# Graph attention edge stage: exponentials and node row read from PSUM, and VectorE's work around the first message product reordered

## The diff under test

The exponentials are written twice: first into a region of a PSUM bank, from which the four message products take them, then into the ring as before, where `main` reads them as the denominator columns; a new semaphore, `den_put`, lets `main` wait for the second write. The node row that the one-hots are compared with is copied once into the same bank and read from there. On VectorE two of the four sums of parts that followed the second product now precede the first, and the first group of one-hots, which preceded the first product, follows the other two sums.

```diff
@@ -711,7 +711,7 @@
         M0 = ps(ctx, "pB_M0")
         M1 = ps(ctx, "pB_M1")
 
-        names = """asc_ready main_done asT_done ad_summed scans_done sT_done zz_ready al_ready flags_ready eprep_done ex_done
+        names = """asc_ready main_done asT_done ad_summed scans_done sT_done zz_ready al_ready flags_ready eprep_done ex_done den_put
             msg_ready part_saved part_added cn_done place_steps nodes_ready apart_ready ohT_ready w1_saved h_turned ad_staged adE_done
             consts
             q_done qparts_ready qq_ready nd_done den_ready rden_ready fix_ready msgT_ready wm_done st_ready var_ready norm_steps
@@ -834,6 +834,8 @@
                 la.then_inc(S["asT_done"], 1)
 
             def main(b, u, g):
+                if g == 0:
+                    pe.wait_ge(S["den_put"], b + 1)
                 if g % 2 == 0:
                     pe.wait_ge(S["msg_ready"], b * BH + g // 2 + 1)
                 pe.wait_ge(S["part_saved"], b * B + (B + g - 1 if g < 2 else B + g - 2))
@@ -1003,7 +1005,8 @@
                     stage_logits(b + 1)
                     apart_from_nodes(b + 1, 1 - u, dst_next, 0)
                 act.wait_ge(S["eprep_done"], b + 1)
-                s.activation(ring[u][:, :, D:ROW], df[:], ACT.Exp).then_inc(S["ex_done"], 1)
+                s.activation(psC[:, 256:256 + BT * H].rearrange("p (t h) -> p t h", h=H), df[:], ACT.Exp).then_inc(S["ex_done"], 1)
+                s.activation(ring[u][:, :, D:ROW], df[:], ACT.Exp).then_inc(S["den_put"], 1)
                 if n is not None and u == 0:
 
                     act.wait_ge(S["nd_done"], n + 1)
@@ -1066,7 +1069,7 @@
                 if i == 0:
                     dve.wait_ge(S["place_steps"], b * 2 + 2)
                 q = slice(4 * i, 4 * i + 4)
-                d.tensor_tensor(oh[u][:, q, :], iota_d[:].unsqueeze(1).broadcast_to([128, 4, P1]),
+                d.tensor_tensor(oh[u][:, q, :], psC[:, 384:384 + P1].unsqueeze(1).broadcast_to([128, 4, P1]),
                                 dloc[:].rearrange("p g t -> p (g t)")[:, q].unsqueeze(2).broadcast_to([128, 4, P1]), ALU.is_equal)
 
             def windows(b, h):
@@ -1098,6 +1101,8 @@
             dve.wait_ge(S["consts"], 3)
             dve.wait_ge(rec_in[0], 16 * B)
             places(0, 0)
+            d.tensor_copy(psC[:, 384:384 + P1], iota_d[:]).then_inc(S["consts"], 1)
+            dve.wait_ge(S["consts"], 4)
             placed(0)
             for i in range(4):
                 onehots(0, 0, i)
@@ -1134,20 +1139,23 @@
                 d.tensor_tensor(df[:], zz[:, 0], zz[:, 1], ALU.subtract).then_inc(S["eprep_done"], 1)
                 dve.wait_ge(S["flags_ready"], b + 1)
                 d.tensor_tensor(ring[u][:, :, ROW:ROW + H], zz[:, 1], ring[u][:, :, MW - 1:MW].broadcast_to([128, BT, H]), ALU.mult)
-                if not last:
-                    onehots(b + 1, o, 0)
+                w = windows(b, 0)
+                for i in (4, 5):
+                    added(b, i, w)
 
                 def weigh(i):
                     if i == 0:
                         dve.wait_ge(S["ex_done"], b + 1)
                     q = slice(4 * i, 4 * i + 4)
-                    d.tensor_tensor(messages(u, q), messages(u, q), ring[u][:, q, D:ROW].unsqueeze(3).broadcast_to([128, 4, H, C]), ALU.mult).then_inc(S["msg_ready"], 1)
+                    d.tensor_tensor(messages(u, q), messages(u, q),
+                                    psC[:, 256 + 4 * i * H:256 + 4 * (i + 1) * H].rearrange("p (t h) -> p t h", h=H).unsqueeze(3).broadcast_to([128, 4, H, C]),
+                                    ALU.mult).then_inc(S["msg_ready"], 1)
                 weigh(0)
                 weigh(1)
-                w = windows(b, 0)
-                for i in range(4, 8):
+                for i in (6, 7):
                     added(b, i, w)
                 if not last:
+                    onehots(b + 1, o, 0)
                     onehots(b + 1, o, 1)
                 weigh(2)
                 if n is not None and u == 0:
```

## What the kernel has to compute

```python
ei = jnp.concatenate([edge_index, jnp.stack([loops, loops], axis=0)], axis=1)
src, dst = (ei[0], ei[1])
h = (x @ W).reshape(n, H, C)                       # n = 6250, H = 8, C = 32
a_src = jnp.sum(h * att_src, axis=-1)
a_dst = jnp.sum(h * att_dst, axis=-1)
alpha = jax.nn.leaky_relu(a_src[src] + a_dst[dst], NEG_SLOPE)
amax = jax.ops.segment_max(alpha, dst, num_segments=n)
ex = jnp.exp(alpha - amax[dst])
denom = jax.ops.segment_sum(ex, dst, num_segments=n)
coef = ex / (denom[dst] + 1e-16)
msg = h[src] * coef[:, :, None]
out = jax.ops.segment_sum(msg, dst, num_segments=n)
```

## Baseline

| what | before |
|---|---|
| median of 3 runs | 3,213.14 us (3,212.09 to 3,226.57) |
| the profiled execution | 3,220.16 us, its span 3,218.5 us |
| busy: TensorE, VectorE, ScalarE, GpSimd | 2,258.4, 2,124.3, 1,614.8, 2,156.8 us |
| mean granted TensorE clock | 0.851 |

### One profiled run, no edit

One profiled execution on the slowest core, in us unless ns is written; L12 is line 12 of the kernel. 1 busy time (PEld: TensorE's weight loads), 2 busy tenths in 40 slices (PEclk: granted clock), 3 DMA queues, 4 the chain that ended last, 5 costly groups with the idle time before them and its releaser, 6 DMA issues. The chain is left out here.

```text
span 3218.5 us, 61021 instructions
## 1 busy us (share of the span) xinstructions
PE 2258.4 (70%) x10014; PEld 1595.9 (50%) x10014; DVE 2124.3 (66%) x4721; ACT 1614.8 (50%) x4890; POOL 2156.8 (67%) x2148
## 2 busy tenths in 40 slices
PE   2777366776776767777677766776667666488879
PEld 1444145554554545555555545554555454355558
DVE  2666467666766767667666767676666766588834
ACT  1344155655555655556555655555555555156600
POOL 4544277777777777777777777777777777367700
PEclk8899578888889888888878888888888887699979
DMA  8433265556565666556556665566566656233217
GB/s 182 132 104 104 57 138 129 130 132 138 130 135 130 137 135 133 127 132 135 129 130 133 134 131 131 129 134 133 126 132 135 137 126 122 72 105 103 80 50 205
DMA packets 414866, 403.61 MB, mean 125 GB/s; under 512 B 166836, under 2 KB 357546, under 8 KB 414463
## 3 DMA queue, kind: packets, MB, share of 16 engines
q0 software_dynamic: 83728, 239.39, 34.1%
q1 hardware_dynamic: 311230, 138.06, 17.6%
q10 hardware_dynamic: 19630, 23.82, 2.3%
HBM read 342.68 MB, written 58.35 MB: 125 GB/s over the span
## 5 line engine op out<-in xcount | busy, mean ns | idle before, releaser
L799 POOL DMA_INDIRECT ring<-h_tab,recb x1664 | 1788.9, 1075 | 622.5 <-issue 483.9
L841 PE MATMUL pB_P<-ring,oh 128*126 128x273 f32 x3328 | 1076.5, 475 | 363.7 <-DVE ring L1144 363.7
L841 PEld LDWEIGHTS pB_P<-ring,oh 128*126 128x126 f32 x3328 | 735.1, 231 | 591.4 <-issue 388.9
L1144 DVE TENSOR_TENSOR ring<-ring 128x1024 f32<-128x1024 f32 x416 | 499.3, 1221 | 173.6 <-ACT ring L1006 167.9
L962 ACT ACTIVATE part<-pB_P 126x273 f32<-126x273 f32 x832 | 327.3, 397 | 453.9 <-PE pB_P L841 449.8
L1082 DVE TENSOR_TENSOR acc<-acc,part 125x273 f32 x836 | 370.5, 443 | 182.5 <-DVE acc L1082 101.7
L947 ACT ACTIVATE away<-dstb,nodes 125x256 bf16<-125x256 int16 x832 | 352.6, 495 | 15.9 <-DMA dstb<-dsti_d 15.9
L1069 DVE TENSOR_TENSOR oh<-iota_d,dloc 128x504 f32<-128x504 f32 x416 | 280.9, 676 | 0.0
L952 ACT ACTIVATE ohT<-away,epsc 125x1024 bf16<-125x1024 bf16 x208 | 236.5, 1137 | 0.1
L870 PE MATMUL pB_C<-ident,scb 64*128 64x64 f32 x208 | 46.0, 305 | 155.4 <-DVE scb L1116 155.4
L935 ACT ACTIVATE nodes<-wbneg 125x8 f32 (+1 forms) x104 | 21.7, 209 | 247.8 <-issue 247.8
(11 more groups left out here) (361 smaller groups left out, 3951.4 us busy)
## 6 DMA issues: line engine op xcount, KB each, us to landing
dstb<-dsti_d SPq DMA_DIRECT2D x832, 62.5 KB
ring<-h_tab,recb POOLq DMA_INDIRECT x1664
recb<-rec SPq DMA_DIRECT2D x832, 4.0 KB
penb<-pen SPq DMA_DIRECT2D x832, 8.0 KB
swT_d<-swT ACTq DMA_DIRECT2D x50, 250.0 KB, 2.5
swT<-swT_d SPq DMA_DIRECT2D x50, 250.0 KB, 3.0
node_d<-srow SPq DMA_DIRECT2D x50, 132.8 KB
ownc<-node_d SPq DMA_DIRECT2D x50, 132.8 KB
```

The costliest lines, as they stand in the source:

```text
L799: pool.indirect_dma_start(out=ring[u][:, g * T + t, 0:ROW], out_offset=None, in_=h_tab[:, :], in_offset=bass.IndirectOffsetOnAxis(ap=recs[ ...
L841: last = t_.matmul(psP[BANK[g]][0:P1, 0:MW], oh[u][:, g * T + t, :], ring[u][:, g * T + t, :], start=(t == 0), stop=(t == T - 1))
L1144: d.tensor_tensor(messages(u, q), messages(u, q), ring[u][:, q, D:ROW].unsqueeze(3).broadcast_to([128, 4, H, C]), ALU.mult).then_inc(S["ms ...
```

## A guess before measuring

The prediction took GpSimd's queue as nearly full (2,288 of 2,411 us), with VectorE's chain of waits nearly as long. Of 150 us from gathers and 60 us from the reorder it counted 110 us: 3,103 us, range 3,035 to 3,180.

## On the chip

The edit saved 2.8% of the run time.

The median fell from 3,212.6 to 3,124.1 us (four runs each; 3,113.3 to 3,138.4 after), a ratio of 0.972 with a 95% interval of 0.967 to 0.977: 88.5 us. The profiled execution after took 3,138.4 us, its span 3,136.7 us, at a mean granted TensorE clock of 0.853 (0.851 before).

What follows compares the result with a forecast made beforehand.

Steps and rivals of the forecast that it cites:

- The size of that term: Edge stage, GpSimd gathers held up by VectorE operations with both inputs in SBUF: 225 us excess, of which 150 us goes.
- The share: Products and one-hots, 780 us of VectorE's time against 370 us of sums, carry about two thirds of the gathers' excess.
- A PSUM operand at no cost to VectorE: VectorE: 512 elements with one input in PSUM took 679 ns, 504 with both in SBUF 676 ns.
- The reorder: VectorE, wait for the exponentials: two sums replace one one-hot group there, saving about 0.6 us per batch, 60 us in all.
- strongest argument against itself: Gathers only fill slack; register loads plus two sums delay the first product 0.5 us per batch: 3,265 us; slower given 0.11.
- The overlap: VectorE's chain of waits is nearly as long as GpSimd's queue, so of 150 + 60 us only 110 us count.
- The extra activation: The added activation was claimed to be off the path; no size given.

## Afterwards

### Why the prediction came out right, and which of its steps missed

The forecast was 3,103 us, in a range of 3,035 to 3,180; it was 3,124.1 us.

**The main cause.** Message products and one-hots no longer hold up GpSimd's gathers, since one of their two inputs now lies in PSUM. With the changed order, instructions and semaphores kept and only these operands put into an SBUF tile, the kernel took 3,236.2 us instead of 3,124.1: the operand's memory is worth 112 us (108 us, if each is counted from the kernel before as timed beside it). Gather time rose with it from 1,611.6 to 1,796.7 us, and ScalarE's idle time until a gather landed from 14.5 to 157.7 us (153.0 in the kernel before). By the Trainium skill ("SBUF — State Buffer", section "Who interferes with whom") a VectorE instruction with two inputs in SBUF contends with a GpSimd instruction that reads SBUF, and one with at most one SBUF input, outside the two-port modes, does not. The traces agree: gathers that began within a product took 1.54 us on average when it had both inputs in SBUF (157 of 166 over 0.96 us) and 0.95 us when one was in PSUM (none of 279). The wait lies near the gather's start, as 667 of 680 held-up gathers ended 0.79 to 0.85 us after a VectorE instruction did. Which access of the gather it is that waits, no run here shows.

**The size of that term.** The mean gather took 0.135 us more than a quiet one of 0.94 us, 225 us in all; two thirds of this excess, 150 us, were to go, and 177 us went. The share was read well: gathers that began within a product or a one-hot group carried 162 us of the excess before and 2 us after. The rest came mainly from the sums, which kept both inputs in SBUF, but which fewer gathers met (218 instead of 308). Before the change products carried 99 us of it and one-hots 63, 61% and 39%, where their VectorE times (499 and 281 us) suggested 64% and 36%. The split depends on the order of the work: in the new order, products alone from PSUM brought gather time from 1,796.7 to 1,653.7 us and one-hots as well to 1,611.6, so 77% and 23%.

**A PSUM operand at no cost to VectorE.** Right: a product took 1,213 ns after 1,221 before, a one-hot group 675 after 676.

**The reorder was to bring 60 us.** This step failed. With products alone from PSUM, the new order took 3,149.2 us and the old one 3,124.2: it costs 25 us. The prediction read the 1.6 us per batch in which VectorE waited for the exponentials as a hole that two sums would fill. But these sums need four window numbers in registers. In the old order the loads stood behind the first two products, 2.4 us of VectorE's work, and the idle time that the trace gives to "issue" before the sums was 55.0 us; in the new order they stand ahead of the first product, behind a last short step of the preparation (0.28 us in the traced batch), and it is 198.7 us, 1.9 us per batch. The first product began 2.62 us after the end of the preparation, against 2.16 us in the old order (means of 104 batches). The prediction's strongest argument against itself had named just this, as a delay of 0.5 us per batch; its other half, that the gathers fill only slack, was wrong, and so the time did not rise. With the loads alone moved ahead, to where VectorE waits for TensorE, the changed kernel took 3,058.8 us, 65 us less. How much the two moved sums bring then, against the old order with the same operands, no run shows.

**The overlap.** Of 150 us from the gathers and 60 us from the reorder, the forecast counted 110, since VectorE's chain was taken to be nearly as long as GpSimd's queue. That the chain takes over is borne out: after the change the gathers ended ScalarE's wait in 7 batches of 104 instead of 52, and moving VectorE's register loads, with gather time unchanged (1,610.5 us), still gave 65 us. With the loads moved, gathers ended this wait in 33 batches again, so the two are close. But that the sum came near is partly luck, as two errors offset each other: the gathers alone gave 108 to 112 us, what was counted for both terms together, and the reorder, with the extra activation, took 15 to 25 us away where it should have added.

**The extra activation** was said to be off the path. It was not isolated; together with the new order and with all operands in SBUF it costs 0.5% (ratio 1.0047).

### What to carry to other kernels

Where GpSimd issues gathers beside VectorE, compare a gather's mean with its quiet minimum and look in the timeline at what VectorE was running when a long one began: here, one input of a tensor-tensor operation moved from SBUF to PSUM gave 3% without making VectorE any faster. When work is moved into a wait, move its register loads as well: price the hole by what the moved instructions need before they can start, not by their own durations. A gain in one queue ends where the next chain takes over, so look for the new last wait right away; here moving the register loads off it was worth another 65 us.

### What was not expected of the hardware

Four register loads ahead of a VectorE instruction that waited for nothing else in the trace cost 1.35 and 1.76 us of idle time in two traced batches, three of the sums that they serve (0.45 us each) or more. And the gathers do not only meet the long products: after the change, the 218 that began within a sum of 0.45 us still took 1.04 us on average instead of 0.94. The two scans for the running maximum show the same split by operand within one kernel: 37 gathers that began in the first scan, which has one input in PSUM, took 0.945 us on average, and 71 that began in the second, with both inputs in SBUF, took 1.099 us.
